# A graph network layer on one core: value additions of a round spread over two chunks, a ScalarE copy moved to the end of its step, and a rearranged prologue

### What is the reference?

```python
h = relu(layernorm(x))                                   # 12500 x 16
for i in range(3):
    W   = (edge_attr @ edge_w[i] + edge_b[i]).reshape(E, 16, 16)
    msg = einsum('ei,eio->eo', h[src], W)
    agg = segment_sum(msg, dst, num_segments=N)
    h   = agg + h @ root_w[i] + root_b[i]
    if i < 2:
        h = relu(batchnorm(h, gamma[i], beta[i]))
h = relu(h)
out = x + h @ pred_w + pred_b
```

### What does the change do?

- `x_add_step`, which took all three chunks' value additions at chunk 0 of the next round, now takes a list: chunk 0's addition is made at chunk 0 of the next round, and those of chunks 1 and 2 at its chunk 1. The base of each chunk is loaded into a register just ahead of its addition, where all were loaded first.
- ScalarE's `edge_step` for the next chunk stands at the end of its step, behind `gcopy_step`.
- In the prologue the loads of x and of the source rows are split in two by partitions, the first part a multiple of 16; the cast of `dst` moves from VectorE to ScalarE; the two reductions over three tiles become four element-wise minima and maxima; the reductions of `ends_bank` are made four blocks at a time (the banks are laid out anew for it); ScalarE's turned copies take all groups at once, for which VectorE first clears the PSUM tile; and the second chunk's `far_step` and `hot_a_step` of layer 0 come ahead of the first chunk's `dist_step`.

```diff
--- before.py
+++ after.py
...
@@ -331,13 +338,15 @@
                 sp.dma_start(code_s[j][:], code_table[c, :].to_broadcast([ROWS, PICKED * P])) \
                   .then_inc(s_codes[j], 16)
 
-            sp.dma_start(x_early, rows_of(x)).then_inc(s_x, 16)
+            for part in EVEN_ROWS:
+                sp.dma_start(x_early[part], rows_of(x)[part]).then_inc(s_x, 16)
             for j in range(SLOTS):
                 load_src(one(j), j)
-            sp.wait_ge(s_x, 16)
+            sp.wait_ge(s_x, 32)
             sp.dma_start(dst_i, dst).then_inc(s_dst, 16)
-            sp.dma_start(src_i.rearrange("b (c e) -> b c e", c=CROWS),
-                         src_rows.rearrange("(b c) e -> b c e", c=CROWS)).then_inc(s_rowsrc, 16)
+            for part in EVEN_BLOCK:
+                sp.dma_start(src_i.rearrange("b (c e) -> b c e", c=CROWS)[part],
+                             src_rows.rearrange("(b c) e -> b c e", c=CROWS)[part]).then_inc(s_rowsrc, 16)
             sp.dma_start(cols_i, src_cols).then_inc(s_rowsrc, 16)
             for j in range(SLOTS):
                 load_attr(one(j), j)
...
@@ -507,6 +517,7 @@
         def _(pe):
             mm = nc.tensor.matmul
             pe.wait_ge(s_const, 6)
+            pe.wait_ge(s_blank, 1)
 
             pe.wait_ge(s_rows, 1)
             def turn_over(q):
@@ -523,14 +534,14 @@
             pe.wait_ge(s_prep, 3)
             for n in range(2 * EB):
                 m, k = n // EB, n % EB
-                last = nc.tensor.transpose(ends_bank(n)[0:BLOCK, :], chunk_ends[m][:, k * BLOCK:(k + 1) * BLOCK],
+                last = nc.tensor.transpose(ends_bank(m, k)[0:BLOCK, :], chunk_ends[m][:, k * BLOCK:(k + 1) * BLOCK],
                                            ident[:])
             last.then_inc(s_ends_t, 1)
             for q in range(SLOTS, TURNS - 1):
                 turn_over(q)
             pe.wait_ge(s_prep, 6)
             for n in range(2 * EB):
-                last = mm(ends_bank(n)[:, 0:BLOCK], ones[0:BLOCK, :], ends_diag[:, n, :], start=True, stop=True)
+                last = mm(ends_bank(n // EB, n % EB)[:, 0:BLOCK], ones[0:BLOCK, :], ends_diag[:, n, :], start=True, stop=True)
             last.then_inc(s_ends_b, 1)
             turn_over(TURNS - 1)
             for layer in range(LAYERS):
@@ -682,14 +693,13 @@
             copy = lambda o, i: nc.scalar.activation(o, i, ACT.Copy)
             act.wait_ge(s_ln, 6)
             nc.scalar.activation(ln_b[:], ln_a[:], ACT.Sqrt).then_inc(s_ln_std, 1)
+            act.wait_ge(s_dst, 16)
+            copy(facts[:, :, REL], dst_i).then_inc(s_prep, 1)
             act.wait_ge(s_share, 2 + GROUPS)
             for q in range(TURNS):
                 act.wait_ge(s_turn, q + 1)
-                for g in groups(q):
-                    part = slice(g * GW, g * GW + D)
-                    last = copy(turn_nodes(q)[part].rearrange("q (p k) -> q k p", k=BCOLS),
-                                ps_g[part, q % SLOTS, 0:NB].rearrange("q (k p) -> q k p", k=BCOLS))
-                last.then_inc(s_turned, 1)
+                copy(turn_nodes(q).rearrange("q (p k) -> q k p", k=BCOLS),
+                     ps_g[0:rows(q), q % SLOTS, 0:NB].rearrange("q (k p) -> q k p", k=BCOLS)).then_inc(s_turned, 1)
             act.wait_ge(s_iota, 2)
 
             for layer in range(LAYERS):
@@ -750,7 +760,6 @@
                     if later := ahead(r, j, last, 2):
                         far_step(*later, first and j + 2 < SLOTS)
                     if then := ahead(r, j, last, 1):
-                        edge_step(*then, first and j + 1 < SLOTS)
                         dist_step(*then, first and j + 1 < SLOTS)
                     if later:
 
@@ -768,6 +777,8 @@
                         nc.scalar.activation(x_sum[:, 0:EARLY_X], ones[0:X_ROWS, 0:1].to_broadcast([X_ROWS, EARLY_X]), ACT.Copy,
                                              scale=0.0).then_inc(s_zero, 1)
                     gcopy_step(r, j, first)
+                    if then:
+                        edge_step(*then, first and j + 1 < SLOTS)
 
                 if layer == 0:
                     far_step(0, 0, True)
@@ -778,11 +789,13 @@
                     act.wait_ge(s_prep, 1)
                     nc.scalar.activation(g_sum[:, 0:EARLY_G], ones[:, 0:1].to_broadcast([P, EARLY_G]), ACT.Copy,
                                          scale=0.0).then_inc(s_clear, 1)
+                    far_step(0, 1, True)
+                    hot_a_step(0, 1, True)
                     dist_step(0, 0, True)
                     onehot_step(0, 0)
-                    far_step(0, 1, True)
                 edge_step(0, 0, True)
-                hot_a_step(0, 1, True)
+                if layer > 0:
+                    hot_a_step(0, 1, True)
                 rounds(act, step)
 
                 act.wait_ge(s_whole, layer + 1)
@@ -816,7 +829,9 @@
 
             dve.sem_inc(s_xadd, 1)
 
-            dve.wait_ge(s_x, 16)
+
+            v.memset(ps_g[:, :, 0:NB], 0.0).then_inc(s_blank, 1)
+            dve.wait_ge(s_x, 32)
             wide = lambda t: t[:].unsqueeze(2).to_broadcast([ROWS, COLS, D])
             v.tensor_reduce(ln_a[:], x_early, AX.X, ALU.add).then_inc(s_ln, 1)
             dve.wait_ge(s_ln, 1)
@@ -837,24 +852,32 @@
             v.tensor_scalar(h_rows, h_rows, 0.0, None, ALU.max).then_inc(s_rows, 1)
 
 
-            dve.wait_ge(s_dst, 16)
             rel = facts[:, :, REL]
-            v.tensor_copy(rel, dst_i).then_inc(s_prep, 1)
             dve.wait_ge(s_prep, 1)
             per_run = rel.rearrange("p c (g t) -> p c g t", t=PER_G)
-            for m, op in enumerate((ALU.min, ALU.max)):
-                v.tensor_reduce(chunk_ends[m].rearrange("p (c g) -> p c g", g=GROUPS), per_run, AX.X, op) \
-                    .then_inc(s_prep, 1)
+            for t in range(1, PER_G):
+                if t > 1:
+                    dve.wait_ge(s_ends, t - 1)
+                for m, op in enumerate((ALU.min, ALU.max)):
+                    ends = chunk_ends[m].rearrange("p (c g) -> p c g", g=GROUPS)
+                    last = v.tensor_tensor(ends, per_run[:, :, :, 0] if t == 1 else ends, per_run[:, :, :, t], op)
+                    if t == PER_G - 1:
+                        last.then_inc(s_prep, 1)
+                if t < PER_G - 1:
+                    last.then_inc(s_ends, 1)
 
             by_part = (1.0 / PART, -(PART - 1) / (2.0 * PART), ALU.mult, ALU.add)
-            dve.wait_ge(s_rowsrc, 32)
+            dve.wait_ge(s_rowsrc, 48)
             v.tensor_scalar(code_f, src_i, *by_part).then_inc(s_code_steps, 1)
             dve.wait_ge(s_code_steps, 1)
             v.tensor_scalar(code, code_f, ROUND, -ROUND, ALU.add, ALU.add).then_inc(s_code, 1)
             dve.wait_ge(s_ends_t, 1)
             for m, op in enumerate((ALU.min, ALU.max)):
-                for n in range(m * EB, (m + 1) * EB):
-                    last = v.tensor_reduce(ends_col[:, n:n + 1], ends_bank(n)[0:BLOCK, :], AX.X, op)
+                for k in range(0, EB, 4):
+                    n, many = m * EB + k, min(4, EB - k)
+                    of = ps_p[0:BLOCK, 2 * m + k // 4, :].rearrange("b (n e) -> b n e", e=P) if many == 4 \
+                        else ends_bank(m, k)[0:BLOCK].unsqueeze(1)
+                    last = v.tensor_reduce(ends_col[:, n:n + many], of, AX.X, op)
                 last.then_inc(s_prep, 1)
             dve.wait_ge(s_prep, 5)
             v.tensor_tensor(
...
@@ -1013,16 +1039,17 @@
                     at = g_sum[:, bass.ds(base, CW)]
                     v.tensor_tensor(at, at, ps_g[:, j, G_FEAT], ALU.add).then_inc(s_add, 1)
 
-                def x_add_step(r, first):
-
-                    bases = [base_of(r * SLOTS + i) for i in range(SLOTS)]
-                    dve.wait_ge(s_agg, (r + 1) * SLOTS + done)
-                    if not first:
-                        dve.wait_ge(s_xadd, r + 1 + layer * ROUNDS)
-                    for i in range(SLOTS):
-                        at = x_all[i * GW:i * GW + D, bass.ds(bases[i], CW)]
+                def x_add_step(r, slots, bases):
+
+                    for i in slots:
+                        base = bases[i] if bases else base_of(r * SLOTS + i)
+                        if i == slots[0]:
+                            dve.wait_ge(s_agg, (r + 1) * SLOTS + done)
+                            dve.wait_ge(s_xadd, r + 1 + layer * ROUNDS)
+                        at = x_all[i * GW:i * GW + D, bass.ds(base, CW)]
                         last = v.tensor_tensor(at, at, ps_g[i * GW:i * GW + D, SLOTS - 1, G_X], ALU.add)
-                    last.then_inc(s_xadd, 1)
+                    if i == SLOTS - 1:
+                        last.then_inc(s_xadd, 1)
 
                 def step(r, j, first, last):
                     then = ahead(r, j, last, 1)
@@ -1040,9 +1067,11 @@
                             dve.wait_ge(s_cleared, layer * TURNS)
                     if j:
                         add_step(r, j - 1, first)
```

(29 more changed lines are left out.)

### What does the profiler show before the change?

The page is one execution under the profiler, slowest core; times in us unless marked ns, Lnnn a source line. Parts: engine busy times, 40 slices in busy tenths (PEclk is TensorE's granted clock), DMA queues, the critical chain, the costliest instruction groups (busy, mean ns, idle before and its releaser), DMA issues.

```text
span 7091.4 us, 181713 instructions
## 1 busy us (share of the span) xinstructions
PE 6983.4 (98%) x53960; PEld 6425.2 (91%) x53960; DVE 6722.1 (95%) x10317; ACT 5403.2 (76%) x15726; POOL 5272.4 (74%) x5527
## 2 busy tenths in 40 slices
PE   7999999999999999999999999999999999999999
PEld 6999999999999899999999999989999999999998
DVE  8999999999999899999999999989999999999998
ACT  7777777777777677777777777767777777777776
POOL 5777777777777677777777777767777777777775
PEclk9999999999999999999999999999999999999999
DMA  2221111111121122222221112111112221112111
GB/s 66 32 32 32 32 32 32 32 33 32 32 32 32 31 32 32 32 32 32 33 32 32 32 32 32 32 30 32 32 32 32 32 33 32 32 32 32 32 32 31
DMA packets 620032, 232.56 MB, mean 33 GB/s; under 512 B 431106, under 2 KB 619055, under 8 KB 619732
## 3 DMA queue, kind: packets, MB, share of 16 engines
q1 hardware_dynamic: 444596, 186.77, 10.2%
q0 software_dynamic: 175392, 45.25, 9.7%
HBM read 225.53 MB, written 5.94 MB: 33 GB/s over the span
## 4 chain that ended last, share of the span: by engine, by line
PE 81%; DVE 12%; issue 4%; DVEq 2%; DMA 0%; ACT 0%; POOL 0%; POOLq 0%; ACTq 0%
PE ps_p L545 68%; PE ps_g L574 9%; DVE picked L956 4%; PE ps_g L592 2%; DVE zxs L979 2%; DVE zxs L983 2%; DVE hots_b L897 2%; DVEq L1004 1%; PE ps_g L590 1%; DVE masks L950 0%; DVE place_hot L1000 0%; DVE x_all L1024 0%; PE ps_p L665 0%; PE ps_p L667 0%; PE ps_p L597 0%
## 5 line engine op out<-in xcount | busy, mean ns | idle before, releaser
L449 POOL DMA_INDIRECT zxs<-h_table,src_s x5481 | 5216.4, 952 | 1730.3 <-issue 1680.7
L545 PE MATMUL ps_p<-h_split,hots_a 125*128 125x400 f32 x18792 | 3621.1, 348 | 13.3 <-ACT hots_a L713 12.5
L545 PEld LDWEIGHTS ps_p<-h_split,hots_a 125*128 125x128 f32 x18792 | 3380.9, 188 | 15.2 <-issue 6.9
L545 PE MATMUL ps_p<-h_split,hots_b 125*128 125x400 f32 x12528 | 2491.8, 351 | 0.0
L545 PEld LDWEIGHTS ps_p<-h_split,hots_b 125*128 125x128 f32 x12528 | 2230.9, 188 | 175.9 <-issue 175.0
L713 ACT ACTIVATE hots_a<-fars 125x1536 fp32r<-125x1536 f32 x783 | 1165.0, 1488 | 1567.7 <-PE ps_p L545 1567.6
L721 ACT ACTIVATE onehot<-iota,fact_s 128x32 f32<-128x32 f32 x9396 | 2069.6, 309 | 3.7 <-DMA fact_s<-x_all 3.7
L956 DVE TENSOR_TENSOR picked<-ps_p,masks 128x1200 f32<-128x1200 f32 (+1 forms) x1566 | 1870.2, 1194 | 44.0 <-issue 10.2
L704 ACT ACTIVATE fars<-code_s,rowpart_neg 125x384 f32<-125x384 f16 x3132 | 1663.0, 604 | 17.1 <-DMA code_s<-code_table 16.8
L983 DVE TENSOR_TENSOR zxs<-ps_g,zxs 128x1536 f32<-128x1536 f32 x783 | 1376.4, 1758 | 104.5 <-DMA zxs<-h_table,src_s 7.6
L970 DVE TENSOR_REDUCE zxs<-picked 128x48 f32<-128x1200 f32 x783 | 1098.8, 1403 | 80.8
(11 more groups left out here) (117 smaller groups left out, 913.0 us busy)
## 6 DMA issues: line engine op xcount, KB each, us to landing
code_s<-code_table SPq DMA_DIRECT2D x783, 156.2 KB
zxs<-h_table,src_s POOLq DMA_INDIRECT x5481
attr_s<-in_edge_attr SPq DMA_DIRECT2D x783, 48.0 KB
src_s<-in_src SPq DMA_DIRECT2D x783, 6.0 KB
fact_s<-facts_table SPq DMA_DIRECT2D x780, 9.0 KB
facts_table<-x_all SPq DMA_DIRECT2D x1, 2349.0 KB, 7.6
g_sum<-in_dst SPq DMA_DIRECT2D x1, 1566.0 KB, 6.8
h_table<-zxs SPq DMA_DIRECT2D x12, 125.0 KB
```

Of the source, the lines that this page charges most:

```text
L449: pool.indirect_dma_start(out=to, out_offset=None, in_=h_table, in_offset=bass.IndirectOffsetOnAxis(ap=rows[:, t:t + 1], axis=0)).then_inc ...
L545: last = mm(ps_p[:, bank, 0:PART * D], hot[:, m, k * P:(k + 1) * P], h_split[:, h, m, :], start=(m == 0 and h == 0), stop=(m == PARTS - 1 ...
```

### How fast was the old version?

| | before |
|---|---|
| median of 3 runs | 7094.94 us (7093.32 to 7096.8) |
| profiled execution: its own time / span | 7093.21 us / 7091.4 us |
| granted TensorE clock | 0.996 of full |
| TensorE busy | 6983.4 us (98%) |
| VectorE busy | 6722.1 us (95%) |
| ScalarE busy | 5403.2 us (76%) |
| GpSimd busy | 5272.4 us (74%) |
| chain that ended last | PE 81%, DVE 12%, issue 4%, DVEq 2% |
| first VectorE instruction waits for the load of x | 9.0 us |
| first main pick on TensorE (L545) starts | 53.8 us |

### What was expected?

The prediction took VectorE to bound the rounds, just above TensorE's floor. From 7095 us it took 22 us for the spread and 11 us for the prologue, giving 7062 us, range 7030 to 7100.

### Did it help?

Run time went up by 3.0%.

The changed kernel takes 7305.77 us (median of 4 runs, 7301.2 to 7307.86) against 7095.87 us (7093.32 to 7098.57) for the kernel before on the same chip: ratio 1.0295, 95% interval 1.0277 to 1.0313. It is 3% slower.

What follows compares the result with a forecast made beforehand.

Steps and rivals of the forecast that it cites:

- TensorE and VectorE are almost equally loaded, and VectorE decides: In the rounds, TensorE's floor is about 26.25 us; VectorE costs 0.12 us of each of 261 rounds, some 31 us.
- Spread, the 0.15 us behind the additions go, which brings VectorE under TensorE's floor: 22 us: In chunk 0, spreading additions and register loads ends 0.15 us delay of hots_b group; 20 to 30 us, counted 22.
- The rival that the prediction named: 0.15 us behind additions paid in two chunks: 39 us more, less 11 us, so 7123 us; slower given chance 0.11.
- The copy on ScalarE moves to a place with time to spare and costs nothing: ScalarE's copy in the rounds moves to a place with some 4 us to spare and costs nothing.
- The prologue gives 11 us: Before the rounds: cast off VectorE, reductions 6.75 to 4.5 us, shorter x load, fewer ScalarE copies; 11 us counted.

### Why was the prediction wrong?

The prediction was 7062 us, a gain; the kernel took 7305.77 us, 3% more than before.

**Main cause.** In each chunk VectorE makes a row of four hots_b comparisons (one-hots for TensorE's picks) directly behind its additions. Spreading the value additions left one of them ahead of chunk 0's row, where three had stood. Behind one value addition VectorE ran the row without a gap for anyone, and a gather of GpSimd that met it waited for the whole row: 2.03 us on average in place of 0.94 us. All 258 such rows held up one gather each; of the rows behind three value additions, behind two, or behind a feature addition alone, none did. GpSimd needs 26.2 us for a round's 21 gathers, in rounds of 26.4 us, so nearly all of that came on top: 27.2 to 27.4 us a round. That the spread does it, by way of GpSimd, is shown by three runs. With the spread alone undone the kernel took 7078.13 us against 7091.26 us. With the spread and the moved ScalarE copy put into the kernel before it took 7321.06 us against 7099.35 us. And with one of seven gathers left out, which gives GpSimd time to spare, the changed kernel took 7076.76 us although its gathers were stretched just as often. That it hangs on the one addition ahead is read from the rows of these traces; no run changed that alone, and why it is so stays open.

**"TensorE and VectorE are almost equally loaded, and VectorE decides."** The two loads stand on the chain as they were read: 26.25 us for TensorE, 26.37 us for VectorE. A third engine was left out. GpSimd looked idle by a quarter (74% busy), but each of its gathers is followed by 0.30 us of "issue": 5216 us of gathers and 1681 us of issue are 97% of the span. This is the step that failed: what the change does to GpSimd was put at nothing, without a reason, as the change adds no work to it. In its place each round's stretched gather came with 1.1 us, and GpSimd could take about 0.2 us a round.

**"Spread, the 0.15 us behind the additions go, which brings VectorE under TensorE's floor: 22 us."** Wrong by itself too, from the reading on. The prediction took the 1.28 us of the hots_b group in chunk 0, against 1.13 us in another chunk, for a sequencer that falls behind after three additions. It was a gather that met the group: with six gathers in place of seven and the same three additions ahead, where hardly a gather met it, the group took 1.19 us on average in place of 1.29 us. Spread, it takes 1.12 us in chunk 0, 1.25 us on average in chunk 1 and 1.24 us in chunk 2, so little is gained: all hots_b operations together are busy for 942.9 us, against 946.2 us before. And the 1.12 us in chunk 0 are the very rows in which GpSimd waits instead. With six gathers in both kernels, where GpSimd stands in nobody's way, the mean round is 26.46 us with the spread and 26.39 us without it: no gain where 22 us were expected, and by one trace each some 18 us lost. The rival that the prediction named, a cost paid in another chunk as well, had this direction, but by another mechanism, and its price of 28 us net is an eighth of what was measured.

**"The copy on ScalarE moves to a place with time to spare and costs nothing."** Borne out without the spread: with the copy and the prologue alone changed the kernel gained 13 us, and ScalarE's share of the chain stayed at 0%.

**"The prologue gives 11 us."** About right in its size: 13 us with the copy, by the run in which only the spread was undone, and 7.1 us of them stand before the first product (64.2 us in place of 71.3 us). Its parts were not as estimated. The load of x ended at 6.7 us in place of 9.1 us, the cast's 3.33 us left VectorE, but the four element-wise minima and maxima took 6.6 us and not 4.5 us, hardly less than the two reductions (6.75 us).

**The gathers and the row.** Of the 258 held gathers 245 began 0.08 us before the row or later, and ended 1.02 to 1.03 us after the last of its four operations, much as if they had begun when the row was over. The other 13 were under way 0.10 us or more before the row, and ended 0.12 to 0.13 us after it. With the row cut into two pairs, one ahead of the additions, nearly all were of the second kind: the kernel took 7107.58 us, one gather of the rounds took 1.53 us and all others 1.4 us or less. The Trainium skill, page "SBUF — State Buffer", section "Who interferes with whom", says that a VectorE operation in a two-port mode holds a port pair that it shares with GpSimd for the whole instruction, that `tensor_scalar` can enter such a mode, and that DMAs issued by GpSimd then wait for their descriptors. The traces agree that a gather can wait for VectorE. They show a longer wait than for one operation (0.34 us): it lasted for four in a row (1.12 us). They also show the other outcome, at rows that stand behind other additions: there the gather took 0.94 to 1.17 us, and an operation of VectorE up to 0.58 us. That the port is the link wasn't measured, and what decides which of the two waits stays open.

### What carries over to other kernels?

Add an engine's issue time between its instructions to its busy time before calling it idle: an engine at 74% busy and 24% issue is a bottleneck in waiting, and a change that never touches it can push it over. Where VectorE and GpSimd's gathers run side by side, moving a small VectorE operation can change which of the two engines waits at the next row of operations, so compare the gathers' mean duration between two traces before looking for a cost in what was moved. An operation that takes longer in one place than in another need not be held up by what stands ahead of it in its own queue: look first at what the other engines do at that moment. If two traces have the same busy times and the rounds differ, look at which engine's lead over its consumer shrinks in the first rounds.

### What did the runs show of the hardware?

- Rows of four VectorE comparisons (256 half-precision elements a partition, 0.26 us apart) meet GpSimd's gathers in two ways. Behind one addition on 16 partitions the row takes 1.12 to 1.13 us whatever the gathers do, and every gather that begins from 0.25 us before it to 0.50 us into it takes over 1.3 us, up to 2.24 us (246 of 246 in the changed kernel, 245 of 245 with the spread in the kernel before, 253 of 253 with six gathers). Behind two or three such additions, or behind an addition on 128 partitions alone, the row takes 1.13 to 1.41 us, and none of the 982 such gathers in the kernel before and the changed one takes more than 1.17 us.
- How long such a row holds a gather depends on which began first. Gathers that began 0.10 us or more before it ended 0.12 to 0.13 us after its end (13 in the changed kernel, 248 at the pairs); those that began 0.08 us before it or later ended 1.02 to 1.03 us after it (245 in the changed kernel), where a free gather takes 0.94 us.
- Four element-wise operations on every third element (128 x 1044 each) took 6.6 us in all, no faster than two reductions over 128 x 3132 elements.
